# Four attentions: projections moved up front into three fp32r terms, heads in one stream of 80 units

## What was changed

All of Q, K and V is projected at the start of an attention: activations and weights are split into a high and a low fp32r part, and three products (high-high, high-low, low-high) are summed. V stays in SBUF; Q and K parts go through a ring of four buffers to memory, and each pair's are loaded back, two pairs at a time. The 80 units of the four pairs then run as one written-out stream without meeting points. Inverse sums are made for eight units at a time, stored, read back broadcast over 64 partitions, and multiplied by GpSimd. The output projections also use three fp32r terms, with the weight loaded during the stream.

```diff
+            parts = [(kind, half) for kind in "kvq" for half in range(2)]
...
+                @block.gpsimd
+                def _(pool):
+                    for kind, last in (("k", begin[1]), ("q", begin[5])):
+                        for r in range(RINGS):
+                            pool.wait_ge(stored[r], stores_by(last, r))
+                        load_pair(pool, 0, kind, first_in)
+                    pool.wait_ge(first_in, 16 * 9)
...
+                        terms = [(a, b, k) for a, b in ((w_hi, s_hi), (w_hi, s_lo), (w_lo, s_hi)) for k in range(DC)]
+                        if kind == "v":
+                            for i in (2 * n, 2 * n + 1):
+                                for t, (a, b, k) in enumerate(terms):
+                                    ins = pe.matmul(bank[0:TN, x % 8, 256 * (i % 2):256 * (i % 2) + 256],
+                                                    b[:, k, TN * i:TN * i + TN], a[:, ci % 2, k, :],
+                                                    start=(t == 0), stop=(t == len(terms) - 1))
+                        else:
+                            s = COLS[n]
+                            for t, (a, b, k) in enumerate(terms):
+                                ins = pe.matmul(bank[:, x % 8, 0:s.stop - s.start], a[:, ci % 2, k, 128 * (j % 2):128 * (j % 2) + 128],
+                                                b[:, k, s], start=(t == 0), stop=(t == len(terms) - 1))
+                        ins.then_inc(summed, 1)
...
-                            for m in range(2):
-                                pe.matmul(pout[:, TN * (2 + m):TN * (3 + m)], ones[:, :],
-                                          diag[:, (2 * q + m) % 4, :], start=True, stop=True)
...
+        units = [(j, h, i) for j in range(PAIRS_) for m in range(0, NT, 2) for h in range(2) for i in (m, m + 1)]
...
+                    sp.dma_start(r_d[x, :, 0:n].rearrange("h (p i) -> p h i", p=TN),
+                                 inverse[:, a:b].rearrange("p (h i) -> p h i", h=2)).then_inc(inv_out, 16)
+                    sp.wait_ge(inv_out, 16 * (x + 1))
...
+                        sp.dma_start(inverse_all[64 * h:64 * h + 64, x % 2, 0:n], r_d[x, h:h + 1, 0:n].to_broadcast((64, n)))\
+                            .then_inc(inv_in[x % 2], 16)
...
+                    pool.tensor_tensor(dst, dst, by, ALU.mult).then_inc(scaled, 1)
...
+                for s in range(NU + 4):
+                    turn_part(s - 2, 0)
+                    score_part(s, 0)
+                    turn_part(s - 2, 1)
+                    duo_sum((s - 4) // 2, s % 2, 0)
+                    score_part(s, 1)
+                    turn_part(s - 2, 2)
+                    duo_sum((s - 4) // 2, s % 2, 1)
+                    score_part(s, 2)
...
-        with nc.Fori(0, HEADS // 2 - 1) as pair:
-            turn(pair, False)
-        turn(HEADS // 2 - 1, True)
...
+def out_features(nc, c, o_t, w, bv_d, bias_d, pick, residual_d=None):
...
+                    terms = [(a, b, k) for a, b in ((o_hi, w_hi), (o_lo, w_hi), (o_hi, w_lo)) for k in range(DC)]
+                    for t, (a, b, k) in enumerate(terms):
...
+                        ins = pe.matmul(ps[:, x % 8, 0:cb - ca], b[:, k, 128 * o:128 * o + 128], a[:, k, ca:cb],
+                                        start=(t == 0), stop=(t == len(terms) - 1))
```

More of the change, by code:

```diff
@@ L325, in _ @@
                     ins.then_inc(added, 1)
[L328 to L367, removed]
 def mlp(nc, c, src_t, w1_d, w2_d, b1, b2_d, parts, out_d):
@@ L560, in attention @@
         p_lo = sb("at_plo", [TN, 2, NT, 2 * TN], F32R)
[L561 to L572, removed]
+        lower = sb("at_lower", [64, 2, 2 * TN])
+        inverse_all = sb("at_all", [128, 2, 4 * TN])
+        UNITS = 2 * NT
+        NU = UNITS * PAIRS_
+        neg_max = sb("at_max", [TN, NU])
+        total = sb("at_sum", [TN, NU])
+        inverse = sb("at_inv", [TN, NU])
         pscore = ctx.enter_context(nc.psum_tensor(f"at_ps_{nc.next_id()}", [128, 5, 512], F32))
@@ L580, in attention @@
         pieces = [[(0, 512), (512, 1024), (1024, N)], [(TAIL, TAIL + 512), (TAIL + 512, N), (0, TAIL)]]
[L582 to L647, removed]
@@ new lines, in attention @@
+        units = [(j, h, i) for j in range(PAIRS_) for m in range(0, NT, 2) for h in range(2) for i in (m, m + 1)]
+        keys = [(i // 2 * 2 + 2 if causal else NT) for _, _, i in units]
+        turns = [-(-n // 4) for n in keys]
+        upto = lambda u: sum(turns[:u])
+        norms = [(j, k) for j in range(PAIRS_) for k in range(3)]
+        n_units = lambda j, k: (UNITS * j + 8 * k, UNITS * j + min(8 * k + 8, UNITS))
+        with stage(nc, "kq_in0", "kq_in1", "scored", "masked", "max_ready", "exp_done", "turned", "hi_done", "lo_done", "pv_done",
+                   "half_out", "added", "inv_made", "inv_out", "inv_in0", "inv_in1", "scaled", "sent", "early_in") as (
+                block, kq_in0, kq_in1, scored, masked, max_ready, exp_done, turned, hi_done, lo_done, pv_done, half_out, added,
+                inv_made, inv_out, inv_in0, inv_in1, scaled, sent, early_in):
+            kq_in, inv_in = (kq_in0, kq_in1), (inv_in0, inv_in1)
@@ new lines, in _ @@
+                if send is not None:
+                    table_d, rows, slots = send
+                    each = EC // len(norms)
+                    ends = [each * x for x in range(len(norms))] + [EC]
+                for x in range(len(norms)):
+                    if send is not None:
+                        for t in range(ends[x], ends[x + 1]):
+                            pool.indirect_dma_start(table_d, bass.IndirectOffsetOnAxis(ap=slots[:, t:t + 1], axis=0),
+                                                    rows[:, t, :], None).then_inc(sent, 16)
+                    scale(x)
@@ new lines, in _, with score_part, turn_part, duo_sum @@
+                pool.wait_ge(scaled, len(norms))
+                if send is not None:
+                    pool.wait_ge(sent, 16 * EC)
+            @block.tensor
+            def _(pe):
+                def score_part(u, n):
+                    if not u < NU:
+                        return
+                    j, h, i = units[u]
+                    if u % UNITS == 0 and n == 0 and j >= 1:
+                        pe.wait_ge(kq_in[j % 2], 16 * 9 * ((j + 1) // 2))
+                    w = TN * keys[u]
+                    there = [(a, min(b, w)) for a, b in pieces[u % 2] if a < w]
+                    if n >= len(there):
+                        return
+                    a, b = there[n]
+                    if u >= 2 and n == 0:
+                        pe.wait_ge(exp_done, u - 1)
+                    if u >= 1 and a == (0 if u % 2 else 1024):
+                        pe.wait_ge(exp_done, u)
+                    r = slice(64 * h, 64 * h + 64)
+                    pe.matmul(score[u % 2][0:TN, a:b], q_two[j % 2][h][:, TN * i:TN * i + TN], k_hi[j % 2][h][:, a:b],
+                              start=True, stop=False)
+                    ins = pe.matmul(score[u % 2][0:TN, a:b], q_two[j % 2][h][r, TN * i:TN * i + TN], k_lo[j % 2][r, a:b],
+                                    start=False, stop=True)
+                    if n == len(there) - 1:
+                        ins.then_inc(scored, 1)
+                def turn_part(u, n):
+                    if not 0 <= u < NU or n >= turns[u]:
+                        return
+                    if n == 0:
+                        pe.wait_ge(exp_done, u + 1)
+                    g = upto(u) + n
+                    if g >= 2:
+                        pe.wait_ge(lo_done, g - 1)
+                    for t in range(4 * n, min(4 * n + 4, keys[u])):
+                        ins = pe.transpose(pturn[0:TN, g % 2, TN * (t % 4):TN * (t % 4) + TN],
+                                           p[:, u % 2, TN * t:TN * t + TN], c.ident[0:TN, 0:TN])
+                    ins.then_inc(turned, 1)
+                def duo_sum(q, half, piece):
+                    if not 0 <= q < NU // 2:
+                        return
+                    (j, h, _), u = units[2 * q], 2 * q + 1
+                    if half == 0 and piece == 0:
+                        pe.wait_ge(lo_done, upto(u + 1))
+                        if q >= 1:
+                            pe.wait_ge(added, q)
+                    src = (p_hi, p_lo)[half]
+                    cut = keys[u] * 7 // 10
+                    for t in (range(cut), range(cut, keys[u]))[piece]:
+                        ins = pe.matmul(pout[:, 0:2 * TN], v[:, t, 2 * j + h, :, :].rearrange("p a d -> p (a d)"),
+                                        src[:, q % 2, t, :], start=(half == 0 and t == 0),
+                                        stop=(half == 1 and t == keys[u] - 1))
+                    if half == 1 and piece == 1:
+                        ins.then_inc(pv_done, 1)
+                for s in range(NU + 4):
[7 more added lines that the diff above has]
+                    score_part(s, 2)
@@ new lines, in _, with high_part @@
+            @block.scalar
```

(237 more changed lines are left out.)

554 lines of the change are left out of this document (221 added, 333 removed).

## The program it belongs to

```python
def _cross_mha(q_in, kv_in, in_w, in_b, out_w, out_b):
    ...
    q = (q_in @ Wq.T + bq).reshape(B, T, H, HD) * HD ** (-0.5)
    k = (kv_in @ Wk.T + bk).reshape(B, S, H, HD)
    v = (kv_in @ Wv.T + bv).reshape(B, S, H, HD)
    att = jax.nn.softmax(jnp.einsum('bthd,bshd->bhts', q, k), axis=-1)
    o = jnp.einsum('bhts,bshd->bthd', att, v).reshape(B, T, D)
    return o @ out_w.T + out_b
```

## Baseline

| | |
|---|---|
| median of 3 runs | 4135.07 us |
| profiled execution, its span | 4132.22 us, 4130.5 us |
| TensorE matmul busy | 3151.3 us (76%) |
| TensorE weight load busy | 2369.3 us (57%) |
| VectorE busy | 2140.1 us (52%) |
| ScalarE busy | 1738.3 us (42%) |
| GpSimd busy | 1235.6 us (30%) |
| mean granted TensorE clock | 0.882 |

### One profiled run, no edit

The page is one execution under the profiler, slowest core; times in us unless marked ns, Lnnn a source line. Parts: engine busy times, 40 slices in busy tenths (PEclk is TensorE's granted clock), DMA queues, the critical chain, the costliest instruction groups (busy, mean ns, idle before and its releaser), DMA issues. The chain is left out here.

```text
span 4130.5 us, 49227 instructions
## 1 busy us (share of the span) xinstructions
PE 3151.3 (76%) x16638; PEld 2369.3 (57%) x16638; DVE 2140.1 (52%) x3886; ACT 1738.3 (42%) x3912; POOL 1235.6 (30%) x1414
## 2 busy tenths in 40 slices
PE   0216657999848881899998487888999889997498
PEld 0102225777636561467776366766777677775486
DVE  5105574666532112577776366555666456665333
ACT  0000005666514341544444265545666456663322
POOL 4775543555513332043331022211111111111300
PEclk8557778999968895999999599999999999999699
DMA  1225551000147883444431200000000000001312
GB/s 55 48 50 167 152 146 44 11 11 3 28 144 223 287 260 92 165 137 120 129 109 42 76 8 13 3 11 16 8 8 0 11 16 8 8 0 44 112 61 87
DMA packets 183357, 300.96 MB, mean 73 GB/s; under 512 B 27931, under 2 KB 105417, under 8 KB 179850
## 3 DMA queue, kind: packets, MB, share of 16 engines
q1 hardware_dynamic: 132745, 180.00, 13.1%
q0 software_dynamic: 50432, 118.74, 10.7%
HBM read 248.11 MB, written 50.18 MB: 72 GB/s over the span
## 5 line engine op out<-in xcount | busy, mean ns | idle before, releaser
L982 DVE TENSOR_TENSOR at_plo<-at_pt,at_phi 125x500 fp32r<-125x500 f32 (+1 forms) x864 | 483.8, 586 | 251.9 <-ACT at_phi L904 233.3
L904 ACT ACTIVATE at_phi<-at_pt 125x500 fp32r<-125x500 f32 (+1 forms) x864 | 444.4, 519 | 240.8 <-PE at_pt L825 222.2
L806 PE MATMUL at_ps<-at_kh,at_q 128*125 128x512 f32 (+6 forms) x896 | 372.2, 415 | 137.6 <-PEq L79 86.9
L825 PE MATMUL at_pt<-ident,at_p 125*125 125x125 f32 x2880 | 463.4, 277 | 14.7 <-DVE at_plo L982 10.2
L825 PEld LDWEIGHTS at_pt<-ident,at_p 125*125 125x125 f32 x2880 | 411.1, 188 | 92.7 <-DVE at_plo L982 41.6
L965 DVE TENSOR_REDUCE at_max<-at_ps 125x1 f32<-125x1250 f32 (+4 forms) x320 | 421.4, 1317 | 59.6 <-PE at_ps L806 56.8
L919 ACT ACTIVATE at_p<-at_ps,at_max 125x1250 f32<-125x1250 f32 (+4 forms) x320 | 382.3, 1195 | 125.6 <-DVE at_max L965 123.8
L765 POOL TENSOR_SCALAR at_diag<-ident,at_inv 125x125 f32<-125x125 f32 x320 | 192.9, 603 | 783.3 <-DVE at_inv L955 478.7
L1858 ACT ACTIVATE g_hot<-g_plain,g_edges 128x125 f32<-128x125 f32 x704 | 223.0, 388 | 254.0 <-PE g_pm L1842 225.1
L1219 PE MATMUL g_ps<-g_got,g_hot 128*125 128x512 f32 x336 | 189.6, 714 | 181.5 <-DMA g_got<-support,g_edges 107.9
L806 PE MATMUL at_ps<-at_kl,at_q 128*125 128x512 f32 (+6 forms) x896 | 326.2, 365 | 0.0
(11 more groups left out here) (286 smaller groups left out, 6075.9 us busy)
## 6 DMA issues: line engine op xcount, KB each, us to landing
w_ring<-in_L_ffn_w SPq DMA_DIRECT2D x128, 512.0 KB
ml_w<-in_mlp_w SPq DMA_DIRECT2D x64, 256.0 KB
h_edges<-em_both SPq DMA_DIRECT2D x11, 1024.0 KB
g_h<-h_edges SPq DMA_DIRECT2D x11, 1024.0 KB
y_moe<-mo_y POOLq DMA_DIRECT2D x64, 156.0 KB
x<-x_sb SPq DMA_DIRECT2D x3, 2500.0 KB
g_got<-nodes,g_edges POOLq DMA_INDIRECT x176
g_got<-support,g_edges POOLq DMA_INDIRECT x168
```

Of the source, the lines that this page charges most:

```text
L806: ins = pe.matmul(score[u % 2][0:TN, a:b], q_two[h][:, TN * i:TN * i + TN], k[:, a:b], start=(m == 0), stop=(m == 1))
L825: ins = pe.transpose(pturn[0:TN, g % 2, TN * (j % 4):TN * (j % 4) + TN], p[:, u % 2, TN * j:TN * j + TN], c.ident[0:TN, 0:TN])
L904: act.activation(p_hi[:, u // 2 % 2, 4 * n:4 * n + m, TN * (u % 2):TN * (u % 2) + TN], pturn[0:TN, g % 2, 0:TN * m].rearrange("p (a b) -> ...
L982: dve.tensor_tensor(p_lo[at], pturn[0:TN, g % 2, 0:TN * m].rearrange("p (a b) -> p a b", b=TN), p_hi[at].bitcast(F32), ALU.subtract).then_ ...
```

## Measured

Run time went up by 4.0%.

The kernel after took 4304.44 us (median of 10 runs, 4274.99 to 4323.23), the kernel before 4136.06 us beside it: ratio 1.0395, 95% interval 1.0369 to 1.0422. That is 168 us slower, where 315 us faster was forecast. The profiled execution took 4307.88 us, its span 4306.2 us.

What follows compares the result with a forecast made beforehand. TensorE was taken to set the pace; four attentions saving 252 us and four output projections 52 us gave 4135 - 304 = 3831 us, put at 3820 us because one long stream also fills TensorE's remaining gaps. Range 3735 to 3905 us.

Steps and rivals of the forecast that it cites:

- a unit costs 3.6 us: Noncausal streams: old unit of about 3.82 us, less 0.2 us for diagonal products, times 80 units per attention.
- the same gain as the others: Causal attention: shorter units but the same boundaries, so also some 63 us saved; 252 us for four attentions.
- Dropping the diagonal products: Attention stream: diagonal products leave it, saving 0.2 us per unit, 16 us per attention.
- The projections: Start of each attention: Q and K need 54 us, V 31 us, on TensorE.
- The danger named: Ring of stores delays projections, inverse sums' memory trip delays stream: 80 us or more per attention, about 4160 us; slower 0.03.
- The output projections: After each attention: about 48 us becomes 28 us plus about 7 us for splits; 13 us less each, 52 us for four.
- the mechanism of the forecast: Per attention, 162 us of projections, turn boundaries, filling and draining become 115 us; output projections save 13 us each.
- 76 us were forecast: Cross attention with output projection: some 63 us saved in the attention and 13 us in its output projection.
- not 300: Cross attention's stream: 80 units of 3.82 - 0.2 us, and 10 us to fill and drain.
- not 35: One output projection in three terms: 120 x 0.23 = 28 us and about 7 us for the splits.
- not 105: Cross attention's projections and hand-over: 10 us to load and split, 85 us of products, 10 us to hand over.

## Looking back

### Why the prediction was wrong

The forecast was 3820 us, 315 us faster; the kernel became 168 us slower, 4304.44 us. The main cause is one slice. The change multiplies the low part of K over the head's own 64 rows, between products of 125 and 128 rows, where the old kernel used 128 rows throughout. With that product over 128 rows the new kernel took 3987.59 us, 317 us less, and the old kernel with 64 rows there took 4497.95 us, 360 us more. (The first of these adds a small cross term of two heads to the scores; it shows what the shape costs.)

- **The step that failed: a unit costs 3.6 us.** I carried the old unit of 3.82 us over to the new stream, took off 0.2 us for the diagonal products, and put the new operand shape at nothing. In the new trace the 64-row product of 512 columns starts 0.33 us after the 128-row one and the next instruction 0.43 us after it, where the old kernel had 0.23 and 0.24 us: about 0.3 us more for going over to 64 rows and back. With three such excursions a unit takes 4.56 us, against 3.89 us with 128 rows throughout; the difference is less than three times 0.3 us, probably because the shorter unit also holds waits for other engines. When the 64-row product was issued twice running, it added only 0.22 us per 512 columns and a unit grew by 0.55 us: the cost lies in going over and back, not in the product. Around the 64-row product the weight loads start together with their matmuls, after a gap of about 0.25 us, and not 0.23 us ahead of them as in the old kernel. The Trainium skill's page TensorEngine Tiling (Array Packing), under Key Properties, says that changing the tiling mode drains TensorE. The spacings here look like such a drain, of about 0.3 us there and back, but no run shows that a 64-row product counts as a change of that mode.

- **The causal attention was given the same gain as the others.** Its stream ran at a mean granted clock of 0.58, mostly at 1.2 GHz, and took 394 us; with 128 rows it ran at 0.93 and took 253 us. That is 141 of the 317 us from one of four attentions. The clock of the old kernel's causal attention fell from 0.94 to 0.74 with nothing but the 64 rows put in, and its time grew by 107 us. Before the new stream TensorE had waited 7.1 us at the hand-over; the other streams begin slowly too (0.63 in the first 55 us of the first one) and then run at 1.00, where the causal one stays at 0.57 and 0.59 in its two halves. That the 64 rows bring the lower clock is shown. By what step they do so, and why only among the causal stream's short units, is not.

- **Dropping the diagonal products was to save 0.2 us per unit.** It saved almost nothing. With the 64 rows gone two units took 7.69 us in the cross stream, against 7.65 us in the old kernel. Putting products of that size back gave 3994.41 us against 3987.59 us, within the noise, and left the unit of the spatial and cross streams as it was, at 3.89 and 3.90 us. In the kernel with 128 rows and without those products, an extra VectorE reduction on every unit, of 0.58 us on a noncausal one, cost 90 us (4077.49 us). TensorE's 104 of 112 us busy in an old turn were read as TensorE setting the pace of the unit, but inside the stream its waits on VectorE and ScalarE took up what was removed: 17.5 us and 19.1 us for its weight loads in 280 us of the cross stream.

- **The projections were sized well.** Forecast 85 us for Q, K and V; in the first attention the products run from 649.4 to 736.3 us, 87 us, and in the cross attention they take 94 us. The wait at the hand-over was 6.5 to 7.1 us on TensorE. The store ring, which I named as the danger, held ScalarE up for 23 us in all four attentions together (15.3 us on K's stores, 7.6 us on Q's). The danger named, the ring and the inverse sums' trip through memory, is not what made the kernel slower: with both left in and the 64 rows gone it was faster than the old one, by 151 us.

- **The output projections were priced too kindly.** They were to give 13 us each. About 11 us of that was the wait for weight or bias, which lies inside the 102 us that I also counted for the last turn: the same time twice. In the new kernel the first layer's and the cross attention's projection together still take 96.4 us of work and waiting, against 96.6 us before; the other two went from 95.2 to 82.2 us. In the first layer TensorE waits 23.5 us, because GpSimd issues the last 17 of its edge sends at about 1.5 us each ahead of the last multiplication by the inverse sums, as the end of this timeline of GpSimd in the kernel after shows:

```profile
1146.27 1.19 POOL L784 DMA_INDIRECT table<-rows,slots  x1 [0.30 <-issue]
1147.77 1.19 POOL L784 DMA_INDIRECT table<-rows,slots  x1 [0.30 <-issue]
1148.98 0.73 POOL L775 TENSOR_TENSOR s_t<-s_t,at_all 128x250 f32<-128x250 f32 x1
```

Without the 64 rows the change gives 151 us (ratio 0.9633), about half of the forecast 315. So the mechanism of the forecast, fewer meeting points and cheaper projections, was there, at half its size. In the cross attention the trace of that run shows where the rest went: TensorE needed 36 us less there than in the old kernel, output projection included, where 76 us were forecast. The stream took 320 us and not 300, the output projection with its wait 41 us and not 35, projections and hand-over 109 us and not 105, and 11 us of wait had been counted twice. The first layer's tail comes on top.

### What to carry to other kernels

When a change alters the number of rows that a matmul contracts over, price it as a new instruction, above all where it alternates with products of another row count: look at the spacing of starts, not at busy time, which hides it. Look at the weight loads too: here those that started together with their matmuls, and not ahead of them, marked the place. Saving half an operand tile was not worth three switches per unit. A tile of 128 rows with the low part in both halves, as the old kernel has it, avoids them, and 64-row products grouped together should make them fewer; neither was run in the new stream. And before counting removed TensorE work as time, ask whether the loop through the other engines has room for a shorter unit.

### What the runs showed of the hardware

- An fp32r product over 64 rows between 128-row ones costs about 0.3 us more per excursion at a granted clock of 1.00, at both lengths here: from the high product to the instruction behind the low one 0.76 us against 0.47 us with 512 columns (3667.01 to 3667.77, before 3412.47 to 3412.94), 0.50 us against 0.21 us with 226 (3668.43 to 3668.93, before 3405.86 to 3406.07).
- The matmul records count this as busy time: the transposes of 125 x 125 are recorded at a mean of 329 ns, against 277 ns before (a part of it is the lower clock of the causal stream). The weight loads show it as gaps of about 0.25 us.
- Repeated at once, the 64-row product costs 0.22 us per 512 columns, about the same as a 128-row one (0.23 us).
- The granted clock of a stretch in which TensorE counts as busy for 376 of 394 us was 0.58. A stretch that looks full in the records can still be one mostly at 1.2 GHz.
